# Covariance attention on 16 images: two neighbouring channels in a partition, weights permuted by their DMAs

### Which function is being tuned?

```python
xf = x.reshape(b, c, m)                                   # 16, 256, 16384
g_x = jnp.einsum('ic,bcm->bim', g_w, xf) + g_b[None, :, None]
t = jnp.einsum('ic,bcm->bim', theta_w, xf) + theta_b[None, :, None]
mu = jnp.mean(t, axis=-1)
sigma = jnp.einsum('bim,bjm->bij', t, t) / m - mu[:, :, None] * mu[:, None, :]
sigma = sigma / math.sqrt(ic)
attn = jax.nn.softmax(sigma, axis=-1)
y = jnp.einsum('bij,bjm->bim', attn, g_x)
w_y = jnp.einsum('ci,bim->bcm', w_w, y) + w_b[None, :, None]
return (w_y + xf).reshape(b, c, h, w)
```

### What does the change do?

A partition p holds channels 2p and 2p+1 (as its two units k) in place of p and p+128, for x and for the result. A unit's 128 pieces of 8 KB then lie 128 KB apart in memory in place of 64 KB. The weights come from the host as before, with channel k*128+p in row p; in place of one transfer of the whole array, twelve transfers of 64 partitions each put the theta weights (128 B for a partition), the g weights (256 B) and the output bias (4 B) where the new order wants them, and one brings the two other biases. With that of w_wT there are fourteen on ScalarE's queue. The columns of w_wT are picked with a stride of two at the matmul that makes v.

```diff
-    x_blocks = x.rearrange("b (k p) m -> b p k m", p=P)
-    out_blocks = out.rearrange("b (k p) m -> b p k m", p=P)
+    x_blocks = x.rearrange("b (p k) m -> b p k m", p=P)
+    out_blocks = out.rearrange("b (p k) m -> b p k m", p=P)
...
+        WEIGHT_DMAS = 2 * KB * 3 + 2
...
-                pe.matmul(ps_v, attn4, w_sb[:], start=True, stop=True).then_inc(v_done, 1)
+                pe.matmul(ps_v, attn4, w_sb[:].rearrange("i (p k) -> i k p", k=KB), start=True, stop=True).then_inc(v_done, 1)
...
-            pe.wait_ge(weights_loaded, 2 * 16)
+            pe.wait_ge(weights_loaded, WEIGHT_DMAS * 16)
...
-            act.dma_start(weights_sb[:], weights).then_inc(weights_loaded, 16)
+
+            G, BIAS = KB * IC, 3 * KB * IC
+            for h in range(2):
+                of_half = slice(h * P // 2, (h + 1) * P // 2)
+                rows = weights[:, :].rearrange("(r j) c -> j r c", j=KB)
+                for j in range(KB):
+                    act.dma_start(weights_sb[of_half, j * IC:(j + 1) * IC], rows[j, :, h * IC:(h + 1) * IC])\
+                        .then_inc(weights_loaded, 16)
+                    act.dma_start(weights_sb[of_half, G + j * 2 * IC:G + (j + 1) * 2 * IC],
+                                  rows[j, :, G + h * 2 * IC:G + (h + 1) * 2 * IC]).then_inc(weights_loaded, 16)
+                    act.dma_start(weights_sb[of_half, BIAS + 2 + j:BIAS + 3 + j],
+                                  rows[j, :, BIAS + 2 + h:BIAS + 3 + h],
+                                  allow_slow_non_contiguous=True).then_inc(weights_loaded, 16)
+            act.dma_start(weights_sb[:, BIAS:BIAS + 2], weights[:, BIAS:BIAS + 2]).then_inc(weights_loaded, 16)
             act.dma_start(w_sb[:], w_wT).then_inc(weights_loaded, 16)
-            act.wait_ge(weights_loaded, 2 * 16)
+            act.wait_ge(weights_loaded, WEIGHT_DMAS * 16)
...
-            dve.wait_ge(weights_loaded, 2 * 16)
+            dve.wait_ge(weights_loaded, WEIGHT_DMAS * 16)
```

### What does the profiler show before the change?

One profiled execution on the slowest core, in us unless ns is written; L12 is line 12 of the kernel. 1 busy time (PEld: TensorE's weight loads), 2 busy tenths in 40 slices (PEclk: granted clock), 3 DMA queues, 4 the chain that ended last, 5 costly groups with the idle time before them and its releaser, 6 DMA issues.

```text
span 1288.0 us, 17448 instructions
## 1 busy us (share of the span) xinstructions
PE 1048.5 (81%) x7392; PEld 358.4 (28%) x7392; DVE 575.9 (45%) x605; ACT 332.1 (26%) x456; POOL 450.2 (35%) x381
## 2 busy tenths in 40 slices
PE   5898978879688796877969779698796977969775
PEld 1332323323222232222323223222232222322221
DVE  1363635526264362543626436254362643626434
ACT  1232322213122231222313223122131322313233
POOL 0152533415244151442514415144151442514337
PEclk9999999979999898999989989889898988989988
DMA  9999999999999999999999999999999999999969
GB/s 392 421 417 425 426 426 427 426 427 425 426 426 426 426 426 426 426 426 416 423 426 424 427 403 426 426 409 426 416 422 425 421 425 416 415 426 420 425 283 392
DMA packets 73997, 538.14 MB, mean 418 GB/s; under 512 B 8224, under 2 KB 8384, under 8 KB 8384
## 3 DMA queue, kind: packets, MB, share of 16 engines
q1 hardware_dynamic: 39168, 285.23, 53.1%
q0 software_dynamic: 34560, 251.67, 46.5%
q10 hardware_dynamic: 192, 0.13, 0.0%
HBM read 268.57 MB, written 268.44 MB: 417 GB/s over the span
## 4 chain that ended last, share of the span: by engine, by line
DMA 49%; PE 35%; DVE 7%; ACT 3%; POOL 3%; issue 2%; SPq 1%; DVEq 0%; POOLq 0%
DMA out_dram<-ring 34%; DMA ring<-in_x_dram 15%; PE ps_out L272 14%; PE ps_y L253 11%; PE ps_t L236 5%; DVE ring L416 5%; PE ps_s L243 4%; POOL ring L202 3%; ACT shift L352 1%; PE ps_s L285 1%; SPq L172 1%; DVE tT L408 1%; ACT t_sb L335 1%; PE ps_s L279 1%; ACT t_sb L364 1%
## 5 line engine op out<-in xcount | busy, mean ns | idle before, releaser
L416 DVE SCALAR_TENSOR_TENSOR ring<-ps_out,weights_sb,ring 128x1024 f32<-128x1024 f32 x378 | 471.0, 1273 | 198.4 <-PE ps_out L272 197.2
L272 PE MATMUL ps_out<-y_sb,v_sb 32*128 32x512 f32 x2048 | 360.3, 649 | 49.1 <-DVE ring L416 38.5
L236 PE MATMUL ps_t<-ring,weights_sb 128*32 128x512 f32 x2048 | 270.4, 634 | 119.1 <-DMA ring<-in_x_dram 111.3
L208 POOL DMA_DIRECT2D out_dram<-ring x240 | 132.9, 554 | 628.8 <-DVE ring L416 566.4
L202 POOL TENSOR_TENSOR ring<-ring,shift 128x1024 f32<-128x1024 f32 x120 | 282.7, 2355 | 167.6 <-ACT shift L352 167.6
L408 DVE STREAM_TRANSPOSE tT<-t_sb 128x512 f32<-128x512 f32 x128 | 91.2, 713 | 456.6 <-ACT t_sb L335 430.3
L253 PE MATMUL ps_y<-ring,weights_sb 128*32 128x512 f32 x2048 | 284.1, 668 | 0.0
L352 ACT ACTIVATE shift<-ps_out,weights_sb 128x1024 f32<-128x1024 f32 x120 | 133.8, 1115 | 527.9 <-PE ps_out L272 527.9
L243 PE MATMUL ps_s<-tT 128*128 128x129 f32 x1024 | 155.1, 296 | 41.8 <-DVE tT L408 41.6
L272 PEld LDWEIGHTS ps_out<-y_sb,v_sb 32*128 32x128 f32 x2048 | 107.3, 186 | 248.7 <-issue 104.7
L243 PEld LDWEIGHTS ps_s<-tT 128*128 128x128 f32 x1024 | 130.3, 199 | 164.1 <-DVE tT L408 107.3
(11 more groups left out here) (25 smaller groups left out, 51.0 us busy)
## 6 DMA issues: line engine op xcount, KB each, us to landing
ring<-in_x_dram SPq DMA_DIRECT2D x256, 1024.0 KB, 11.3
out_dram<-ring POOLq DMA_DIRECT2D x240, 1024.0 KB, 32.3
out_dram<-ring SPq DMA_DIRECT2D x16, 1024.0 KB, 5.1
weights_sb<-in_weights_dram ACTq DMA_DIRECT2D x1, 98.0 KB, 5.2
w_sb<-in_w_wT_dram ACTq DMA_DIRECT2D x1, 32.0 KB, 5.7
```

What stands on the lines that cost most here:

```text
L208: pool.dma_start(out_blocks[image, :, k, bass.ts(n, TILE)], ring[:, s]).then_inc(stored[s], 16)
L236: mm = pe.matmul(ps_t[q * IC:(q + 1) * IC, :], theta_sb[:, k, :], chunk(image, n, k, q), start=(k == 0), stop=(k == KB - 1))
L272: mm = pe.matmul(ps_out[:, half, c, :], v_sb[rows, bass.ts(k, P)], y_sb[rows, n % 2, :], start=True, stop=True)
L416: dve.scalar_tensor_tensor(out=x_of, in0=ps_out[:, half, :, :], scalar=w_bias[:, k:k + 1], in1=x_of, op0=ALU.add, op1=ALU.add).then_inc(ou ...
```

### How fast was the old version?

| | us |
|---|---|
| median of 3 runs | 1290.64 |
| lowest and highest | 1290.63, 1292.05 |
| the profiled execution, its own time | 1289.75 |
| its span from the first to the last instruction | 1288.0 |
| TensorE busy | 1048.5 (81%) |
| VectorE busy | 575.9 (45%) |
| GpSimd busy | 450.2 (35%) |
| ScalarE busy | 332.1 (26%) |

### What happened to the run time?

About level: a run takes 0.49% more time than it did.

The change makes the kernel slower by half a per cent: the median went from 1291.13 to 1298.85 us over 9 runs each, a ratio of 1.0049 with a 95% interval of 1.0032 to 1.0066. The profiled execution took 1297.43 us, its span is 1295.4 us.

The account below looks back on a forecast made before the run. The prediction took the DMA transfers to bound the kernel and summed 1290.6 us + 2 (idle engines at the start) + 2 (extra packets) to about 1294.5 us, range 1287 to 1307 us.

Parts of the forecast that it names:

- a reason that lay at the start of the kernel: Start, image 0: late weights delay the first store and idle the engines, 0 to 6 us; slower overall given 0.5.
- the transfers bound the kernel: Whole kernel: DMA engines busy nine tenths or more in every slice but one.
- the plateau wouldn't move: Stretch of slices at 426 GB/s: the doubled distance between pieces was expected to change nothing there.
- small packets take turns with the 8 KB packets of x: Start: 72 weight packets per engine in place of 12, some 0.3 us each, alternating with the loads of x.
- the landing of the weights: Start: weights land at 15 to 24 us, not at 6.9 us, where the first matmul started.
- how long the engines would idle: After the 24 loads, before the first store: delay not made up idles the engines 0 to 6 us; 2 us counted.
- the loads' end: Start: the 24 loads ahead of the first store end at about 60 us; that store went out at 57.8 us.
- The rate of making up: Image 0: TensorE needs an estimated 4 us for a tile arriving in 4.9 us, making up some 7 us or more.
- The engine time of the packets themselves: Weight queue at the start: 960 extra packets add an estimated 1 to 4 us of engine time; 2 us counted.
- The other side: Plateau: wider distance fills half the dips to 403 to 416 GB/s, gives back some 6 us, 1286 us; faster given 0.17.

### Why was the prediction right in its direction, its mechanism and its range, and short on the size?

The forecast was 1294.5 us, slower by about 4 us, for a reason that lay at the start of the kernel. The kernel took 1298.85 us beside 1291.13 us, a ratio of 1.0049 (1.0032 to 1.0066), some 6 to 8 us more.

**The main cause, shown.** The fourteen weight transfers are in at 26.2 us, while the single one had landed by 6.9 us. TensorE can't start image 0 without them, its attention comes late, so the first store goes out at 67.1 us and not at 57.8 us. The 24 loads that fill the ring, the buffers of x, end at about 63.5 us, and until there are stores the DMA engines, which bound this kernel, have nothing to do: from 60 to 80 us they moved 252 GB/s in place of 412. That is 7.5 us of transfer, and nothing later gives it back: from 80 to 1280 us the rate was 420 GB/s after and 419 before. Beside 1290.56 us for the kernel before, the changed kernel took 1292.17 us with the weights permuted by the host and brought by one transfer, 1298.55 us with the fourteen transfers but the old order of channels, and 1302.66 us with one transfer, no extra packet, and weights that came at 28.2 us. So late weights alone are enough for the loss.

**That the transfers bound the kernel and that the plateau wouldn't move: right.** It stood at 426 GB/s before and after, with dips (403 to 416 before, 390 to 417 after) that lie elsewhere in each run.

**That small packets take turns with the 8 KB packets of x: right, and the delay a little underrated.** It was worked out as 0.3 us for each of an engine's 72 packets, and the landing of the weights put at 15 to 24 us; it came at 26.2 us. The size of a turn was right (22 us for 72 packets), but the first small packets only moved some 4 us into the span, where those of the single transfer moved between 2 and 4 us. The queues show 1209 packets of x against 1152 of the weights from 4 to 26 us, one for one. With the loads of x held back the same fourteen transfers were in at 11.0 us, each about 2 us after its issue. The Trainium skill, "DMA: Bandwidth & Descriptors", section "Queues, rings and completion order", says that each engine goes round-robin between the queues that have work, at packet granularity. The trace agrees with the turns; the page's typical packet of about 9 to 17 descriptors in one turn doesn't fit the count of one for one, and here the measurement decides. The same page's section "Anatomy of one DMA — SWDGE (gpsimd) path" puts the fixed part of a transfer at about 2.0 us; ScalarE's queue, which is another path, shows 1.9 to 2.2 us with nothing beside it.

**The step that was mis-sized: how long the engines would idle.** The forecast put the idle time at 0 to 6 us and took 2 us for the sum; it is 7.5 us. Neither figure followed from its own parts: weights at 24 us, 7 us of them made up and the loads' end at 60 us give 7.9 us of idle time, and the middle of the landing, 19.5 us, gives 3.4 us; it allowed for more to be made up where TensorE had waited for loads, but gave that no size. The parts of that step went as follows. The weights are 19.3 us late, of which TensorE made up 10.0 (the first store is 9.3 us late). The rate of making up was guessed too low, at 4 us for a tile of x (2 MB); the trace shows 2.94 us against 4.9 us for a tile's arrival. But the first two tiles, after the long idle time, ran slower and made up nothing: 16 matmuls of theta took 3.64 us, and later 1.92 us. Some 0.7 us were lost again behind the attention, where the granted clock read 0.59 and 0.55 from 62 to 66 us, with TensorE busy for 0.71 of the 2 us ahead, and 1.00 at that point of the kernel before: the first eight matmuls that write the result took 1.86 us in place of 1.14. The loads of the ring end at about 63.5 us (at 62 us where one transfer brings the weights late) and not at 60, which shortens the hole to some 4.5 us, but a second gap of 2.5 us follows at 71 us, which the forecast didn't have: the first store goes out at 67.08 us, the next at 72.02 us, and no load may go before one has landed. And the making up was counted from the arrival rate, when the trace before nearly had the bound: 50.8 us lie between its first matmul and its first store, of which theta waited 9.7 us for loads, so the work itself needs some 41 us. Measured, from the weights to the first store the kernel needs 40.8 us, in the changed kernel (26.27 to 67.08 us) and in the one with a single transfer held back so that its weights came at 18.7 us (18.76 to 59.59 us) alike. With the store due at 57.8 us, weights up to about 17 us are free by this sum, and each microsecond beyond moves the store by one. With 24 us, the late end of the forecast's own landing, that gives a store at 65 us. That the total still came out within the stated range, with this step at under a third of what it was, is owed to the range's width.

**The engine time of the packets themselves: small, and put too high.** The forecast allowed 1 to 4 us and counted 2, a guess that no row before the change had priced. The weights' queue took 4.6% of the engines' time over 22 us, which is 1.0 us, and in the first 60 us the engines moved 399 against 405 GB/s, which is 0.8 us at the plateau's rate. What the packets cost the kernel beyond that, where nothing waits for them, isn't resolved: thirteen unused transfers behind timely weights made the first store 1.5 us later, changed the ratio from 1.0021 to 1.0023 and the median by 2.2 us, and the runs of one kernel differ by more (1289 to 1297 us).

**The other side, that a wider distance fills the dips and makes the kernel faster: not borne out.** The forecast let a filling of half the dips give back 6 us; that is what all the dips to 403 to 416 GB/s come to (81 GB/s short of 426, summed over six slices of 32.2 us, is some 6 us); half of them would be 3. The wider distance with one weight transfer has a ratio of 1.0021 (1.0002 to 1.0039) to the kernel before, with 419 GB/s from 80 to 1280 us in both. With fourteen transfers the ratio is 1.0055 with the old distance and 1.0049 with the wider one. No run shows a gain. A cost of the distance of up to four in a thousand lies within the first interval and isn't seen in the second pair; whether there is one stays open.

### What carries over to other kernels?

Where transfers bound a kernel, ask of every late arrival at the start when the engines next run out of work: find the first store, take from it the time that the compute needs, and what lands before that is free. What landed later was paid for the most part here: 9.3 us beyond that point cost 6.6 us of transfer, 11.2 us cost 9.7. Small transfers beside a deep queue of large ones land by their number of rows and not by their bytes, since their packets take turns with the large ones. So permute weights on the host, which left 1.6 us of the 7.7 us. Sending the small transfers ahead and holding the large loads back is no cure: it brought the weights in at 11.0 us, but one run of it took 17.2 us longer than the kernel before.

### What did the runs show of the hardware that was not expected?

A small packet's turn is counted one for one: 1152 packets with 0.13 MB in all took as long to get through as 1209 packets of x with 8.82 MB, while their share of the engines' time was 4.6%. They slow the loads little (8.82 MB from 4 to 26 us, 9.18 MB in the kernel before), and the loads slow them: a transfer of 32 KB behind thirteen small ones took 16.9 us to land beside the loads, and 1.9 us without them.

The first 32 matmuls after 26 us without work took 3.64 us for 16, the later ones 1.92 us, though the granted clock of these stretches reads 1.00, which is the level of 2.4 GHz. The same 3.64 us stand at the start of the kernel before. In the kernel before, at 34.80 us, eight of these matmuls took 1.94 us where the granted clock reads 0.50, the level of 1.2 GHz, and eight took 1.06 or 1.07 us elsewhere, so the slow start has the pace of the lower level. Whether it is the clock, which these rows then don't show, wasn't tested.
